# Flamingo block with MX feed-forward: weight transposes by DMA, a one-sided clip for two weight groups, and a new instruction order

**Trace summary.** One profiled execution on the slowest core, in us unless ns is written; L12 is line 12 of the kernel. 1 busy time (PEld: TensorE's weight loads), 2 busy tenths in 40 slices (PEclk: granted clock), 3 DMA queues, 4 the chain that ended last, 5 costly groups with the idle time before them and its releaser, 6 DMA issues.

```text
span 51.4 us, 748 instructions; the slowest of 8 cores (49.7 to 51.4 us)
## 1 busy us (share of the span) xinstructions
PE 43.0 (84%) x232; PEld 21.8 (42%) x232; DVE 39.0 (76%) x86; ACT 34.5 (67%) x68; POOL 8.8 (17%) x22
## 2 busy tenths in 40 slices
PE   0999789950999999988999999999999657789900
PEld 0333149620449734534434535345624324346500
DVE  3108310199999999698999989999999999994430
ACT  4500073167899959999979999987897762664400
POOL 5800558100493000230250000000000000000000
PEclk9999999999999999999999999999999999999999
DMA  0099788979987100000000000000000000000023
GB/s 0 32 334 153 194 213 306 338 255 395 328 298 287 56 0 0 0 0 0 0 0 19 6 0 0 0 0 0 0 0 0 0 0 0 0 0 0 13 100 104
DMA packets 1588, 4.41 MB, mean 86 GB/s; under 512 B 176, under 2 KB 432, under 8 KB 1584
## 3 DMA queue, kind: packets, MB, share of 16 engines
q1 hardware_dynamic: 1584, 4.36, 27.9%
HBM read 4.10 MB, written 0.26 MB: 85 GB/s over the span
## 4 chain that ended last, share of the span: by engine, by line
PE 41%; DVE 28%; DMA 16%; issue 6%; SPq 2%; ACT 1%; DVEq 0%
PE ps L705 17%; DMA wraw<-weights_dram 16%; DVE amax_i L486 5%; DVE q_i L496 5%; PE ps L707 4%; PE ps L706 4%; PE ps L691 4%; DVE wq L426 4%; PE ps L683 3%; DVE raw_i L533 3%; PE ps L773 3%; PE ps L744 3%; DVE wamax L403 2%; DVE quant_i L502 2%; PE ps L731 1%
## 5 line engine op out<-in xcount | busy, mean ns | idle before, releaser
L705 PE MATMUL ps<-wraw,ident 128*128 128x512 f32 x24 | 13.0, 623 | 1.8 <-DVE wm L416 1.8
L403 DVE TENSOR_REDUCE wamax<-wraw 128x32 f32<-128x1024 f32 x6 | 7.2, 1208 | 3.4 <-DMA wraw<-weights_dram 3.4
L645 PE MATMUL ps<-warm 128*128 128x512 bf16 x26 | 8.5, 459 | 1.2 <-DVE warm L395 1.2
L257 ACT ACTIVATE wabs<-wraw 128x1024 bf16<-128x1024 f32 x6 | 6.2, 1057 | 1.9 <-DMA wraw<-weights_dram 1.9
L267 ACT ACTIVATE wround<-ps 128x512 bf16<-128x512 f32 x12 | 7.3, 605 | 0.3 <-PE ps L707 0.2
L705 PEld LDWEIGHTS ps<-wraw,ident 128*128 128x128 f32 x24 | 3.8, 189 | 3.8 <-DVE wm L416 2.8
L645 PEld LDWEIGHTS ps<-warm 128*128 128x128 bf16 x26 | 2.8, 115 | 4.6 <-issue 2.6
L706 PE MATMUL ps<-wm,step_up 128*128 128x512 bf16 x12 | 4.5, 379 | 0.0
L707 PE MATMUL ps<-wm,step_down 128*128 128x512 bf16 x12 | 4.5, 379 | 0.0
L214 POOL TENSOR_TENSOR rstd<-ve,neg_half 128x2 f32<-128x2 f32 (+1 forms) x3 | 2.5, 840 | 11.3 <-DVE ve L459 5.7
L272 ACT ACTIVATE wT_gu<-ps 128x1024 bf16<-128x1024 bf16 x4 | 4.1, 1033 | 0.3 <-PE ps L717 0.3
(11 more groups left out here) (94 smaller groups left out, 69.9 us busy)
## 6 DMA issues: line engine op xcount, KB each, us to landing
wraw<-weights_dram SPq DMA_DIRECT2D x6, 512.0 KB, 10.9
row<-row_dram SPq DMA_DIRECT2D x1, 419.0 KB, 5.4
xin<-x_dram SPq DMA_DIRECT2D x1, 256.0 KB, 3.1
lnp<-ln_dram SPq DMA_DIRECT2D x1, 256.0 KB, 13.4
y_dram<-x SPq DMA_DIRECT2D x2, 128.0 KB, 1.7
```

Source lines behind the costliest of these rows:

```text
L257: s.activation(wabs[:, g, :], wraw[:, g, :], ACT.Abs, scale=4.0).then_inc(w_abs, 1)
L403: v.tensor_reduce(wamax[:, g, :].rearrange("p (u n) -> p u n", n=NB), blocks(wraw[:, g, :]), AX.XY, ALU.max, apply_absolute_value=True).th ...
L645: t_.matmul(ps[:, bank, :], warm[:, 0:P], warm[:], start=True, stop=True)
L705: t_.matmul(ps_wr[h], ident[:], wraw[:, g, at], start=True, stop=False)
```

**Old kernel.**

- median of 3 timed runs: 53.91 us (52.76 to 55.66)
- the profiled execution: 53.21 us, its span on the slowest core 51.4 us
- spans of the 8 cores: 49.7 to 51.4 us
- granted TensorE clock: 1.0 in every slice of the profiled core
- busy shares: PE 84%, DVE 76%, ACT 67%, POOL 17%
- chain that ended last: PE 41%, DVE 28%, DMA 16%, issue 6%

**Reference program.**

```python
x = x + tanh(g_xattn[0]) * xattn(layernorm(x), ctx_2048, ...)   # cross attention, latent 64
x = x + tanh(g_ffn[0])   * ffn(layernorm(x), w_gate, w_up, w_down)

def _quantize_elem(x, ebits, mfrac, max_norm):      # x already divided by its block's scale
    ax = abs(x)
    priv = maximum(floor(log2(where(ax == 0, 1.0, ax))), -2 ** (ebits - 1) + 2)
    scale = exp2(priv - mfrac)
    return clip(round(x / scale) * scale, -max_norm, max_norm)
def _q_act(x): return _quantize_mx(x, 2, 3.0, 2.0, 7.5)    # blocks of 32, shared power-of-two scale
def _q_w(w):   return _quantize_mx(w, 2, 1.0, 2.0, 6.0)
def _mx_linear(x, w): return einsum('bsh,oh->bso', _q_act(x), _q_w(w))
# ffn: gate, up = _mx_linear(x, w_gate), _mx_linear(x, w_up)          (256 -> 1024)
#      return _mx_linear(silu(gate) * up, w_down)                     (1024 -> 256)
```

**Modification.**

1. The six groups are transposed by DMA (`dma_start_transpose`, SBUF to SBUF) instead of by 48 products and six copies out of PSUM. The transposes wait in the queue of SyncE, in a fixed order, and land in one tile `wT`.
2. For groups 3 and 4 the bound is added in PSUM by one more product in each half of `weight_round`; `weight_out` applies Relu, which clips from below, and one `weight_min` against twice the bound clips from above. `weight_max_bound` goes for them. Their stored weights are too large by the bound, so ScalarE writes minus the bound over 512 columns (`weight_spread`), that is transposed by DMA too, and added products in `project` and `down` take the bound off.
3. Group 0 is loaded and its maxima are taken in two halves. The last of the four copies of transposed inner values moves from ScalarE to VectorE (`inner_out_last`).
4. The order of work on VectorE, ScalarE and TensorE is new; `residual` moves from before the first weight round to after `moments`; `down(1)` moves ahead of `inner_transpose(2)`.

```diff
 GROUPS = 6
+RAISED = (3, 4)
 GU = 4
...
             sp.dma_start(row[:], row_in).then_inc(param_in, 16)
-            for g in range(GROUPS):
+            for h in range(2):
+                sp.dma_start(wraw[:, 0, h * HI:(h + 1) * HI], wts[0][:, h * HI:(h + 1) * HI]).then_inc(w_first[h], 16)
+            for g in range(1, GROUPS):
                 sp.dma_start(wraw[:, g, :], wts[g]).then_inc(w_in[g], 16)
             sp.dma_start(lnp[:], ln).then_inc(ln_in, 16)
+
+            def weight_turn(g):
+                sp.wait_ge(w_q[g], 1)
+                sp.dma_start_transpose(wT[:, g, :, :, :, :].rearrange("p r c h n -> p (r c h) n"), wq[:, g, :]).then_inc(wT_in[g], 16)
+
+            def bound_turn(g):
+                i = RAISED.index(g)
+                sp.wait_ge(w_spread, i + 1)
+                sp.dma_start_transpose(bT[:, i, :, :, :].rearrange("p r c n -> p (r c) n"), wspread[:, i, :]).then_inc(bT_in[g], 16)
+
+            weight_turn(0)
+            weight_turn(1)
+            bound_turn(3)
+            bound_turn(4)
+            weight_turn(2)
+            weight_turn(3)
+            weight_turn(4)
+            weight_turn(5)
             for t in range(B):
...
             def weight_abs(g):
-                act.wait_ge(w_in[g], 16)
+                if g == 0:
+                    for h in range(2):
+                        act.wait_ge(w_first[h], 16)
+                else:
+                    act.wait_ge(w_in[g], 16)
                 s.activation(wabs[:, g, :], wraw[:, g, :], ACT.Abs, scale=4.0).then_inc(w_abs, 1)
...
                 act.wait_ge(w_bound, g + 1)
-                s.activation(wbound[:, 1, g, :], wbound[:, 0, g, :], ACT.Copy, scale=-1.0).then_inc(w_minus, 1)
+                s.activation(wbound[:, 1, g, :], wbound[:, 0, g, :], ACT.Copy, scale=2.0 if g in RAISED else -1.0).then_inc(w_minus, 1)
+
+            def weight_spread(g):
+
+                act.wait_ge(w_bound, g + 1)
+                bound = wbound[:, 0, g, :].rearrange("p (u c) -> p u c", c=NK).unsqueeze(2).broadcast_to([P, UNITS, WH // 2, NK])
+                s.activation(wspread[:, RAISED.index(g), :].rearrange("p (u w c) -> p u w c", w=WH // 2, c=NK), bound,
+                             ACT.Copy, scale=-1.0).then_inc(w_spread, 1)
...
                 act.wait_ge(w_mm, 2 * g + h + 1)
-                s.activation(wround[:, g, h * HI:(h + 1) * HI], ps_wr[h], ACT.Copy).then_inc(w_out, 1)
-
-            def weightT_out(g):
-                act.wait_ge(wT_mm, g + 1)
-                if g < GU:
-                    s.activation(wT_gu[:, :, :, 2 * g:2 * g + 2, :].rearrange("p m h c n -> p (m h) (c n)"),
-                                 ps_wT.rearrange("p (r c) n -> p r (c n)", c=2), ACT.Copy).then_inc(wT_ok, 1)
-                else:
-                    c = 4 * (g - GU)
-                    s.activation(wT_down[:, c:c + 4, :, :].rearrange("p c s n -> p (c s) n"), ps_wT, ACT.Copy).then_inc(wT_ok, 1)
+                s.activation(wround[:, g, h * HI:(h + 1) * HI], ps_wr[h], ACT.Relu if g in RAISED else ACT.Copy).then_inc(w_out, 1)
...
+            phi_out()
             theta_out()
-            phi_out()
             weight_abs(0)
-            weight_minus(0)
+            g_out()
             exps(0)
             exps(1)
+            weight_out(0, 0)
             weight_abs(1)
+            weight_out(0, 1)
+            probT_out(0)
+            weight_minus(0)
+            probT_out(1)
             weight_abs(2)
-            g_out()
-            probT_out(0)
-            weight_out(0, 0)
-            probT_out(1)
-            weight_out(0, 1)
             latent_out()
...
             s.activation(silu_warm[:], tanh_g[:], ACT.Silu)
+            weight_minus(1)
             weight_out(1, 0)
-            weight_minus(1)
             weight_out(1, 1)
-            weightT_out(0)
+            weight_spread(3)
+            weight_minus(2)
             weight_abs(4)
...
             apply_x2(0)
-            weight_minus(2)
             apply_x2(1)
...
             weight_abs(5)
+            scales_x()
+            weight_spread(4)
             weight_out(3, 0)
             weight_minus(3)
+            weight_minus(4)
             x2_out(0)
-            scales_x()
+            x2_out(1)
+            tokens_out()
             weight_out(3, 1)
-            x2_out(1)
-            weightT_out(1)
-            tokens_out()
             weight_out(4, 0)
-            weight_out(4, 1)
             silu_out(0)
             silu_out(1)
-            weightT_out(2)
-            weight_minus(4)
+            weight_out(4, 1)
+            silu_out(2)
+            silu_out(3)
             weight_out(5, 0)
-            weight_minus(5)
-            weightT_out(3)
             scales_inner(0)
             weight_out(5, 1)
-            silu_out(2)
-            silu_out(3)
-            weightT_out(4)
+            weight_minus(5)
             inner_out(0)
-            weightT_out(5)
+            inner_out(1)
             scales_inner(1)
-            inner_out(1)
             inner_out(2)
-            inner_out(3)
...
+            def weight_max_first(h):
+                dve.wait_ge(w_first[h], 16)
+                part = v.tensor_reduce(wamax[:, 0, h * GB // 2:(h + 1) * GB // 2].rearrange("p (u n) -> p u n", n=NB),
+                                       blocks(wraw[:, 0, h * HI:(h + 1) * HI]), AX.XY, ALU.max, apply_absolute_value=True)
+                if h == 1:
+                    part.then_inc(w_amax, 1)
+
             def weight_max(g):
...
                 dve.wait_ge(w_out, 2 * g + 2)
-                v.tensor_tensor(elements(wclip[:, g, :]), elements(wround[:, g, :]), spread(wbound[:, 0, g, :], UNITS),
-                                ALU.min).then_inc(w_clip, 1)
+                if g in RAISED:
+                    dve.wait_ge(w_minus, g + 1)
+                    v.tensor_tensor(elements(wq[:, g, :]), elements(wround[:, g, :]), spread(wbound[:, 1, g, :], UNITS),
+                                    ALU.min).then_inc(w_q[g], 1)
+                else:
+                    v.tensor_tensor(elements(wclip[:, g, :]), elements(wround[:, g, :]), spread(wbound[:, 0, g, :], UNITS),
+                                    ALU.min).then_inc(w_clip, 1)
...
             def weight_max_bound(g):
-                dve.wait_ge(w_clip, g + 1)
+                dve.wait_ge(w_clip, g - sum(r < g for r in RAISED) + 1)
                 dve.wait_ge(w_minus, g + 1)
                 v.tensor_tensor(elements(wq[:, g, :]), elements(wclip[:, g, :]), spread(wbound[:, 1, g, :], UNITS),
-                                ALU.max).then_inc(w_q, 1)
+                                ALU.max).then_inc(w_q[g], 1)
...
-            weight_max(0)
+            def inner_out_last():
+                dve.wait_ge(iqT_mm, HALVES)
+                v.tensor_copy(iqT[:, HALVES - 1, :, :], ps_iT[HALVES - 1]).then_inc(iqT_last, 1)
+
+            weight_max_first(0)
+            weight_max_first(1)
             weight_bound(0)
+            weight_max(1)
             row_max(0)
...
             row_max(1)
+            weight_bound(1)
             row_sum_inverse(0)
-            weight_max(1)
+            weight_max(2)
             row_sum_inverse(1)
-            weight_max(2)
-            weight_bound(1)
             weight_max(3)
+            weight_bound(2)
+            weight_max(4)
             weight_m(1)
-            weight_max(4)
             weight_min(0)
+            weight_bound(3)
             weight_max(5)
+            weight_m(2)
+            weight_max_bound(0)
             latent_square()
-            weight_bound(2)
             latent_variance()
-            weight_max_bound(0)
             latent_norm()
-            weight_m(2)
+            weight_m(3)
             x2_stats(0)
...
             x2_moments(1)
-            weight_bound(3)
             x2_variance()
+            weight_bound(4)
             weight_min(1)
-            weight_bound(4)
-            weight_m(3)
             x2_shift()
...
             x_max()
-            weight_min(2)
             x_power()
...
             x_clip_rescale()
+            weight_min(2)
+            weight_max_bound(2)
             weight_min(3)
-            weight_max_bound(2)
             weight_bound(5)
-            weight_max_bound(3)
             weight_m(5)
-            weight_min(4)
             inner(0)
...
             inner_power(0)
+            weight_min(4)
             inner_inverse(0)
-            weight_max_bound(4)
             inner_divide(0)
             inner_divide(1)
+            inner(2)
             inner_clip(0)
-            weight_min(5)
-            inner(2)
+            inner_clip(1)
             inner(3)
...
             inner_max(1)
+            weight_min(5)
+            inner_power(1)
             weight_max_bound(5)
-            inner_power(1)
-            inner_clip(1)
             inner_inverse(1)
...
             inner_clip(2)
+            inner_rescale(2)
             inner_clip(3)
-            inner_rescale(2)
```

(103 more changed lines are left out.)

**Estimate beforehand.** TensorE was taken to bound the kernel from about 12.8 us, VectorE from 34.3 us. 0.5 + 0.7 = 1.2 us off 53.2 us gave about 52.0, set at 52.4 us for timed runs up to 53.9; range 50.7 to 54.6.

**Effect.** New time over old: 1.071, so slower.

| | before | after |
|---|---|---|
| timed runs, median | 53.45 us (52.76 to 55.66, 4 runs) | 57.23 us (57.17 to 57.94, 4 runs) |
| ratio after / before | | 1.071, 95% interval 1.041 to 1.101 |
| profiled execution | 53.21 us | 57.17 us |
| spans of the 8 cores | 49.7 to 51.4 us | 51.7 to 55.4 us |
| cores with a mean granted clock under 0.99 | none | 6 |

The change made the kernel slower by 7%. Forecast were 52.4 us, with a range of 50.7 to 54.6. Two further runs of the kernel after took 56.98 and 56.30 us. Ratios leave out runs that look like a second, slower state of the chip, in which cores show a lower granted clock; as this kernel's own loss of clock looks the same, few runs are left, so medians over all runs stand beside them.

The account below looks back on a forecast made before the run.

Parts of the forecast that it names:

- the residual, taken as 0.9 us of work moved to a later place: Between the first weight round and the first gate product, TensorE takes on the residual, 0.9 us.
- The later start of round 0: At the start, maxima of group 1 ahead of row maxima and addend put the first weight round 1.0 us later.
- The gain of 1.5 us between round 0 and the first gate product: TensorE, first weight round to gates: round 1.0 us later, yet gate products about 0.5 us sooner, by less TensorE work.
- the gain of 0.7 us behind the last rescale: At the end: down product of the second token half earlier, last copy on VectorE; about 0.7 us goes.
- The stretch from the product of silu and up to that rescale: VectorE, 34.31 to 46.5 us: one clip pass leaves, another enters, so its length of 12.2 us stays.
- The rival named, a slow crossbar: Groups 2 and 3: 4 us per 256 KB transpose delays second gates 3 us, 55.5 us; slower by over 2%: 0.22.

Follow-up runs that it names:

- the one with five idle products: The changed kernel with five idle products of 128x512 behind the scores, residual left late; 56.52 us (54.80 to 58.34).

**Why the prediction was wrong.**

**The main cause is the start of the new order, not the transposes.** The change takes the residual products out of the stretch ahead of the first weight round (round 0), and puts the maxima of group 1, which wait for their load, ahead of the row maxima and the addend of group 0. TensorE then waited 2.0 to 3.1 us ahead of round 0 instead of 0.3 to 1.8 us, round 0 started 1.1 us later in the median core, and on six of eight cores the granted clock fell from 2.4 to 1.2 GHz, between 1.0 us ahead of the start of round 0 and 1.3 us behind it. There the stretch from round 0 to the transposes of the probabilities took 4.0 to 5.3 us instead of 2.7 us. The time is that of the slowest core, so one such core is enough. With the residual and the early order of VectorE put back, and the DMA transposes, the one-sided clip and all later order kept, the kernel took 53.84 us, ratio 1.023 (1.011 to 1.036), against 57.23 us and 1.071 (1.041 to 1.101) as changed. Neither part was enough alone: with the residual put back it took 56.01 us (1.053), with the maxima of group 1 put behind the addend 55.26 us (1.040). With these two together it took 55.03 us; only with the inverse row sums ahead of the maxima of group 1 as well, as in the kernel before, came the 53.84 us.

**The step that failed is the residual, taken as 0.9 us of work moved to a later place.** I put the wait that it leaves behind, and the clock that the wait can cost, at nothing, and never asked what TensorE would do where the products had stood. Moved alone in the kernel before, they cost 1.5 us (54.31 us against 52.84 us) with the same work and the same start of round 0. A product of 512 bf16 columns follows the next at 0.22 us before and at 0.43 us in the stretch at half clock. The Trainium skill, "TensorE: Matmul & The Clock Gate", section "Wait — 56ns, not 53.3ns?", gives 215.7 ns and 426.7 ns for the two levels; the traces agree. Its section "HAM oscillation — how this bites in real kernels" describes waits of about 3 to 5 us for a transfer, after which the next products start at the low clock. The slowest core of the changed kernel shows that behind 3.10 us; in the kernel before with only the residual moved, 1.37 us was enough on one core.

**The later start of round 0 was right, with its cause.** I said 1.0 us, since the maxima of group 1 stand ahead of the addend; the median core shows 1.1 us. What the later start does to the clock was the part left out.

**The gain of 1.5 us between round 0 and the first gate product was mis-sized.** The terms that I listed do not even give it: 2.6 us off and 1.5 us on (three bound products at 0.2 us each) leave 1.1 us. Measured at full clock, round 0 to the first gate product went from 20.07 to 19.88 us, and round 0 to the product of silu and up from 21.5 to 21.2 us, a gain of 0.2 and 0.3 us. I counted TensorE's work as the path since it was busy for 21.05 of 21.50 us there. Its busy time did fall by 0.7 us, but it waited instead: on a core at full clock 0.20 us for the latent norm and 0.58 us for the quantized tokens, while VectorE waited 0.55 and 0.59 us for the roots on GpSimd. By these waits the path there is the chain norm, output product, statistics, quantization, not the amount of products. The transposes by DMA alone in the old order show it too: the stretch stayed at 21.50 us.

**Of the gain of 0.7 us behind the last rescale less than half came.** From the last rescale to the end of VectorE it went from 2.4 to 2.1 us. The stretch from the product of silu and up to that rescale, which I put down as unchanged, became longer by as much, 12.9 us instead of 12.5 us. Both together are 15.0 us as before on four cores, and 15.5 to 15.6 us on the four where a transpose was held up.

**The rival named, a slow crossbar (the path of the DMA transposes), was not the main cause, but not harmless.** A transpose of 256 KB landed in 3.1 us, where I had feared 4 us, and its issue took 1.24 us of the queue. The second gate products waited for the transposed weights only on the four cores where a transfer was held up, 0.45 to 0.54 us. The Trainium skill, "Advanced Engine Details and Errata", section "X-Bar Transpose (TRN2)", expects 350 to 400 GB/s. Here the two transposes of groups 2 and 3, one behind the other, moved 524 KB in 2.8 us on core 6, with the DMA engines 97% busy; that is 187 GB/s, so the measurement decides:

```profile
35.90:38.70 2.80, 2.80 (x12) 1.41 (x11) 2.65 (x4) 1.25 (x4) 0.00 (x0) 1.00 0.97 187
```

(Core 6 of the changed kernel: window, us, busy us of five engines, granted clock, DMA share, GB/s.)

**A term missing from the sum: the store at the end.** On the slowest core it added 1.6 us, but only 0.6 us of it reached the kernel's time, as the next core took 54.8 us and this one 55.4 us. It is told below.

With the start put back some 2% remain, and they are open. The traces of that run show three things behind the attention: TensorE waits 1.7 to 2.0 us for the latent norm on every core (0.2 us in the kernel before), two cores lose the clock in this wait, and on three others the stretch with the transposes took 0.4 to 1.0 us more. No run took them apart.

**What to carry to other kernels.**

Before moving work out of a gap of TensorE, ask how long the gap becomes and read the granted clock behind it on every core: moving 0.9 us of products out of a gap cost 1.5 us here, while taking 5 us of copies off ScalarE gave nothing that could be measured. In a list that runs in order, a pass that waits for a load must not stand ahead of a pass that others wait for, even where it seems to fill idle time. Work taken off an engine that is 98% busy can give little where the chain of dependences passes through other engines; undo the parts one at a time to see which of them earn.

**What the runs showed of the hardware.**

**Where a load of instructions falls among other transfers, these land later.** The trace has transfers of 16 KB of instructions (q8 of the page), each 0.9 to 1.7 us on one DMA engine, at a time that differs from core to core. From the DMA records of the kernel after (us; "bT landing" is the median of the two bound transposes, "gates to end" the time from the product of silu and up to the end of VectorE):

```
core  instructions               bT landing  gates to end   transfers of y
0     34.20-35.68, 51.05-52.51   3.5            15.61          52.05-53.89
1     25.82-27.05                2.5            15.01          50.65-51.86
2     26.94-28.04, 54.79-56.14   2.5            15.01          51.14-52.27
3     32.11-33.68, 48.93-49.89   3.5            15.51          49.99-51.27
4     28.49-29.83                2.5            15.00          50.30-51.43
5     34.82-36.49, 51.66-52.59   3.6            15.56          52.75-54.03
6     27.13-28.29, 52.24-53.85   2.5            15.00          51.78-54.53
7     31.80-33.42, 48.63-49.57   3.6            15.54          49.70-50.96
```

Where the load fell among the transposes (cores 0, 3, 5, 7), they landed up to 1 us later, and the stretch behind the gates took 0.5 us more; on the other four it did not. Where it fell among the stores (cores 0 and 6), these took 1.84 and 2.75 us instead of 1.1 to 1.3 us. Other traces agree. With the residual and the early order of VectorE put back, the two transposes of groups 2 and 3 took 2.9 us together on the two cores whose load of instructions ended before 26 us, and 3.3 to 4.4 us on the six where it ran between 32.3 and 35.1 us, while they were under way. With only the maxima of group 1 put back, the stores of core 1 took 2.5 us with such a load among them (50.66 to 52.05 us), those of the other cores 1.1 to 1.4 us. Still, no run moved a load of instructions on purpose. In the trace of the kernel before, all such loads had ended before the store.

**The same wait does not always cost the clock.** On core 7 of the kernel after an idle time of 2.54 us ahead of round 0 left it at 1.0, on core 4 one of 1.98 us did not. Core 7, then core 6:

```profile
12.40:18.00 5.60, 5.26 (x28) 3.48 (x28) 5.48 (x11) 5.12 (x15) 2.36 (x4) 1.00 0.73 243
12.40:18.00 5.60, 5.52 (x10) 2.35 (x11) 5.20 (x10) 3.05 (x9) 2.37 (x4) 0.50 0.63 202
```

(The granted clock is 1.00 in the first and 0.50 in the second.) What decides between two cores with the same wait stays open. So a kernel with waits of some 2 us can differ from run to run: the one with five idle products took 54.80 us in one run, with 0.99 or more on all cores, and 58.34 us in another, with three cores under 0.97.
